# A gated graph network on one core: gathering h instead of messages from step 2 on

## The chip, the cores and the metric

The program runs on one core of a Trainium2 chip. The metric is the device time of one execution in microseconds (us), the median of several runs. The engines are PE (TensorE), DVE (VectorE), ACT (ScalarE), POOL (GpSimd) and SP (SyncE, which issues most of the DMA transfers). Each engine works through its own instructions in order and waits on semaphores.

## The reference

N is 3125 nodes with H = 128 features, and there are 103,125 edges (50,000 in both directions and a loop on each node), sorted by target. Five steps of a gated recurrent unit run over the graph:

```python
h = relu(layernorm(x))
for _ in range(5):
    messages = h[col] @ W_msg.T + b_msg
    agg = segment_sum(messages, row)             # per target node
    gi = agg @ W_ih.T + b_ih                     # parts r, z, n
    gh = h @ W_hh.T + b_hh
    r = sigmoid(i_r + h_r); z = sigmoid(i_z + h_z)
    n = tanh(i_n + r * h_n)
    h = (1 - z) * n + z * h
out = x + h
```

## The kernel before, in words

The first 196 us or so build the adjacency counts: `adj` holds, in float16, for each of 25 chunks of 126 source nodes (NCH, KC; the last chunk has 101) how often each of the 3125 targets is reached. VectorE compares keys (`compare`, L602), TensorE counts (L958), ScalarE stages, and transposing DMAs turn the counts. The first step's messages are made and summed beside this.

After that everything is kept transposed, features on the partitions, with the targets in 7 tiles (NT): six of 504 columns and one of 101. `hT` is h in float32.

A step, for s = 1 to 4 (the prose counts steps from 0, so that s = 1 is "step 2" of the title):

- `messages` (L966, `feature_product`) makes W_msg h for a tile of 504 source nodes, a float32 product, which the trace shows as two matmul records. `hi_part` (ScalarE, L741) rounds it, with the bias added, to float16, and `lo_part` (VectorE, L555) keeps the rest as a second float16. One transposing DMA for each tile (`turn_messages`, L327, on SP) puts both into `msgs`.
- `aggregate(j, k0, k1)` (L1083) sums for target tile j over the chunks k: two float16 matmuls for each chunk (high and low part), 50 for a tile. Sums go to PSUM banks 0 and 1 in turn.
- `evac` (ScalarE, L858) copies the sum to the single buffer `aggT`. It waits until the products of the tile before have read that buffer.
- `gru` (L1046 to L1053) makes six float32 products, in the order r, n (two banks), z.
- `gates`: ScalarE does sigmoid r (L848), sigmoid z (L850) and tanh (L852), VectorE five operations (L644, L647, L650, L653, L655), the last of which writes `hT` and posts `h_ready`.

The order on TensorE at the joint of two steps is: the sums of tile 6, `gru` 5, message product 4; then for the next step the sums of tile 0 over chunks 0 to 5, `gru` 6, more of tile 0 and 1 with message products 5 and 6 between, and from there sums of tile j + 1, `gru` j, message product j - 1. `msgs` has one live copy, so SP holds the transfers of message tiles 0 to 4 (HELD_MSGS) until the sums of tile 6 are done, and then issues them; those of tiles 5 and 6 follow when ready. Buffers `featT`, one for each of the 7 tiles, hold what is to be transposed.

In the last step the message products give way to transposes of the finished h (`out_transpose`, L1057), VectorE adds x (`add_x`, L690) and SP writes the tile out (L381). At the very end: sums of tile 6, `out_transpose` 5, then `gru` 6, then `out_transpose` 6.

Step s = 1 to 3 are a hardware loop in which each engine runs the same instructions three times; step 4 is written out.

Of the kernel before, what the change touches and what calls it, by code (L numbers as in the profile page):

```python
# [5 lines left out]
def gnn_gated_recurrent_kernel(nc, x, src, dst, W_msg, b_msg, W_ih, W_hh, b_ih, b_hh, out):  # L6
# [13 lines left out]
    f32, f16, i32 = mybir.dt.float32, mybir.dt.float16, mybir.dt.int32  # L20
    ALU, ACT, AX = mybir.AluOpType, mybir.ActivationFunctionType, mybir.AxisListType

    N, H = x.shape
# [62 lines left out]
    HELD_MSGS = 5  # L86
    assert KC == GRP * BLK and GRP == PER * BATCH and BATCH * SW[0] <= 512 and len(ROUND_OF) == NBAT
# [8 lines left out]
    with ExitStack() as ctx:  # L96
# [18 lines left out]
        bcol, brz, bnd = cols[:, 0:8], cols[:, 8:10], cols[:, 10:14]  # L115
        bndi = bnd.bitcast(i32)
# [8 lines left out]
        def carve(n, dt=f32):  # L125
# [48 lines left out]
        featT = [msgs[:, NCH * 2 * H + 2 * TQ * P * j:NCH * 2 * H + 2 * (TQ * j + len(CHUNKS[j])) * P]  # L174
                 for j in range(NT)]
# [34 lines left out]
        next_bank = (6, 7, 6, 7, 6)  # L210
        agg0 = [msgs[:, NCH * 2 * H:].bitcast(f32)[:, TW * j:TW * (j + 1)] for j in range(EARLY)]
        agg0.append(aggT[:, 0:WIDTH[EARLY]])
        init_bank = [6] * NT
# [63 lines left out]
        out_written = sem("out_written")  # L277

# [15 lines left out]
        def past(n):  # L294


            return n + 1

# [10 lines left out]
        def _(sp):  # L309
# [42 lines left out]
            with sp.If(fast):  # L352

                sp.wait_ge(agg_done, past(NT))
                for j in range(HELD_MSGS):
                    sp.wait_ge(feat_padded, j + 1)
                    sp.wait_ge(msg_lo, NT + j + 1)
                    turn_messages(j, featT)
                for s in range(1, STEPS - 1):
                    for j in range(HELD_MSGS, NT):  # L360
                        if s == 1:
                            sp.wait_ge(feat_padded, j + 1)
# [9 lines left out]
                for j in range(NT):  # L372
                    sp.wait_ge(msg_turned[j], 16 * STEPS)
                xres = msgs[:, mpart(1, 0, 0):].bitcast(f32).rearrange("p (k f) -> p k f", f=H)
                sp.dma_start(xres[0:KC, 0:FULL], x[0:FULL * KC, :].rearrange("(k p) f -> p k f", p=KC)
                             ).then_inc(x_again, 16)
                sp.dma_start(xres[0:ROWS[-1], FULL], x[FULL * KC:N, :]).then_inc(x_again, 16)
                for j in range(NT):
# [3 lines left out]
                                 xres[0:ROWS[k0], k0:k0 + n, :]).then_inc(out_written, 16)  # L382
                sp.wait_ge(out_written, 16 * NT)
# [26 lines left out]
        def _(pool):  # L410
# [37 lines left out]
            with pool.If(fast):  # L448
                pool.wait_ge(blocks_done, NBAT)
                for j in range(NT):  # L450
                    pool.wait_ge(z_summed, past(min(j + 2, NT - 1)))
# [23 lines left out]
        def _(v):  # L475
# [74 lines left out]
            def lo_part(m, j, bank=6, to=featT):  # L550

                v.wait_ge(msg_hi, m + 1)
                tile = to[j].rearrange("p (k a l) -> p k a l", a=2, l=P)
                rows = ROWS[CHUNKS[j][0]]
                nc.vector.scalar_tensor_tensor(  # L555
                    out=tile[:, :, 1, 0:rows], in0=ps[:, bank, 0:WIDTH[j]].rearrange("p (k l) -> p k l", l=rows),
                    scalar=bcol[:, 7:8], in1=tile[:, :, 0, 0:rows], op0=ALU.add, op1=ALU.subtract).then_inc(msg_lo, 1)
# [81 lines left out]
            def gates(g, cols, w):  # L639

                v.wait_ge(r_ready, past(g + 1))
                v.wait_ge(n_summed, g + 1)
                v.wait_ge(n_ready, past(g))
                nc.vector.scalar_tensor_tensor(out=tS[:, 0:w], in0=psH[:, 0:w], scalar=bcol[:, 5:6], in1=rS[:, 0:w],  # L644
                                               op0=ALU.add, op1=ALU.mult).then_inc(gated, 1)
                v.wait_ge(gated, g + 1)
                nc.vector.tensor_tensor(tS[:, 0:w], psI[:, 0:w], tS[:, 0:w], ALU.add).then_inc(n_arg, 1)  # L647
                v.wait_ge(n_ready, past(g + 1))
                h = hT[:, cols:cols + w]
                nc.vector.tensor_tensor(rS[:, 0:w], h, nS[:, 0:w], ALU.subtract).then_inc(h_minus_n, 1)  # L650
                v.wait_ge(h_minus_n, g + 1)
                v.wait_ge(z_ready, past(g + 1))
                nc.vector.tensor_tensor(rS[:, 0:w], rS[:, 0:w], zS[:, 0:w], ALU.mult).then_inc(z_times, 1)  # L653
                v.wait_ge(z_times, g + 1)
                nc.vector.tensor_tensor(h, rS[:, 0:w], nS[:, 0:w], ALU.add).then_inc(h_ready, 1)  # L655

            with v.If(fast):
                for k in range(NCH - 3, NCH):
                    wait_turned(v, k)

                def first_step():
                    for j in range(NT):
                        gates(j, TW * j, WIDTH[j])
# [558 lines left out]
```

## Time and profile before

| what | value |
|---|---|
| median of 3 runs | 656.48 us (654.93 to 657.81) |
| the profiled execution | 656.9 us |
| its span, first to last instruction | 655.1 us |
| outside the span | 1.8 us |
| PE busy | 603.5 us, 92% of the span |
| DVE busy | 305.7 us, 47% |
| ACT busy | 221.5 us, 34% |
| mean granted TensorE clock | 0.992 of full |

Busy time is the time in which an engine has an instruction in work; neighbours overlap at their ends. The chain that ended last is followed back from the last instruction, each step to what released it. A granted clock of 1.00 is 2.4 GHz, 0.50 is 1.2 GHz.

### The profile page before, as it was taken

To read this page: it belongs to the slowest core of one execution; us is meant where nothing else is said; L and a number is where in the kernel's file an instruction comes from. 1 tells how busy PE (TensorE), PEld (TensorE's weight loads), DVE (VectorE), ACT (ScalarE), POOL (GpSimd) and SP (SyncE) were. 2 spreads that over 40 slices of the span, in tenths; PEclk is the share of its full clock that TensorE was granted. 3 is DMA by queue.
4 is the path that set the end of the run, shared out by engine and by line. 5 is a ranking of instruction groups with operands and counts; after the bars stand their busy time and mean duration, and the time that the engine had idled before them with its cause. 6 is when DMAs were issued, how large, how long until landed. Compare 5 with 4: busy or idle time off the path is not lost.

```text
span 655.1 us, 8335 instructions
## 1 busy us (share of the span) xinstructions
PE 603.5 (92%) x3378; PEld 314.0 (48%) x3378; DVE 305.7 (47%) x488; ACT 221.5 (34%) x409; POOL 29.3 (4%) x36
## 2 busy tenths in 40 slices
PE   2278989998899999999999999999999999999994
PEld 1155555655554444444554444454444455444453
DVE  6979999999935730222250222241222223122224
ACT  0597966666645421111130111131111122111111
POOL 2482000000000000000000000000000000000000
PEclk9999999999999999999999999999999999999996
DMA  5159797778860120000041000031000023300001
GB/s 133 39 114 188 134 164 120 146 145 151 137 117 16 34 52 1 0 1 0 1 81 21 0 0 0 0 64 36 0 0 0 0 57 50 92 1 16 17 16 54
DMA packets 124157, 36.01 MB, mean 55 GB/s; under 512 B 115707, under 2 KB 122906, under 8 KB 124124
## 3 DMA queue, kind: packets, MB, share of 16 engines
q1 hardware_dynamic: 123404, 33.94, 27.4%
q0 software_dynamic: 720, 1.61, 0.9%
q8 instruction: 22, 0.36, 0.2%
q14 instruction: 11, 0.09, 0.0%
HBM read 5.28 MB, written 1.60 MB: 10 GB/s over the span
## 4 chain that ended last, share of the span: by engine, by line
PE 70%; DVE 20%; ACT 5%; issue 2%; DMA 1%; SPq 1%; ACTq 0%; DVEq 0%
PE ps L1083 40%; DVE adj L602 16%; PE ps L1046 4%; PE ps L1053 4%; PE ps L1049 4%; PE ps L1047 4%; PE ps L1050 4%; PE ps L1052 4%; PE ps L966 4%; ACT adj L790 1%; DMA adj<-in_x_dram 1%; PE ps L998 1%; PE ps L958 1%; DVE work L602 1%; ACT msgs L809 1%
## 5 line engine op out<-in xcount | busy, mean ns | idle before, releaser
L1083 PE MATMUL ps<-adj,msgs 126*128 126x504 f16 (+2 forms) x1400 | 270.2, 352 | 0.0
L1083 PEld LDWEIGHTS ps<-adj,msgs 126*128 126x128 f16 (+1 forms) x1400 | 127.0, 98 | 143.9 <-issue 12.8
L644 DVE SCALAR_TENSOR_TENSOR work<-ps,cols,work 128x504 f32<-128x504 f32 (+1 forms) x35 | 23.9, 682 | 285.8 <-ACT work L848 284.8
L602 DVE TENSOR_TENSOR adj<-work,adj 128x3072 f16<-128x3072 f16 (+1 forms) x129 | 138.5, 1144 | 5.3 <-PE ps L958 5.3
L858 ACT ACTIVATE work<-ps,cols 128x504 f32<-128x504 f32 (+1 forms) x28 | 17.7, 633 | 281.9 <-PE ps L1053 250.8
L958 PE MATMUL ps<-adj 128*128 128x150 f16 x972 | 80.8, 222 | 20.6 <-DVE adj L602 15.3
L958 PEld LDWEIGHTS ps<-adj 128*128 128x128 f16 x972 | 63.5, 99 | 63.3 <-DVE adj L602 27.0
L998 PE MATMUL ps<-adj,msgs 126*128 126x504 f16 x288 | 83.9, 375 | 0.0
L809 ACT ACTIVATE msgs<-ps 128x450 f16<-128x450 f32 x132 | 71.7, 550 | 32.8 <-PE ps L958 31.1
L650 DVE TENSOR_TENSOR work<-hT,work 128x504 f32<-128x504 f32 (+1 forms) x35 | 21.8, 624 | 29.1 <-ACT work L852 29.1
L966 PE MATMUL ps<-hT,WmT 128*128 128x504 f32 (+1 forms) x70 | 32.8, 550 | 0.0
L1046 PE MATMUL ps<-hT,WhhT 128*128 128x504 f32 (+1 forms) x70 | 32.6, 547 | 0.0
L1052 PE MATMUL ps<-hT,WhhT 128*128 128x504 f32 (+1 forms) x70 | 32.4, 546 | 0.0
L1049 PE MATMUL ps<-hT,WhhT 128*128 128x504 f32 (+1 forms) x70 | 32.4, 546 | 0.0
L852 ACT ACTIVATE work<-work,cols 128x504 f32<-128x504 f32 (+1 forms) x35 | 23.3, 666 | 24.6 <-DVE work L647 24.6
L848 ACT ACTIVATE work<-ps,cols 128x504 f32<-128x504 f32 (+1 forms) x35 | 22.0, 628 | 22.8 <-DVE hT L655 16.2
L1050 PE MATMUL ps<-work,WihT 128*128 128x504 f32 (+1 forms) x58 | 26.4, 537 | 0.0
L1053 PE MATMUL ps<-work,WihT 128*128 128x504 f32 (+1 forms) x58 | 26.4, 537 | 0.0
L1047 PE MATMUL ps<-work,WihT 128*128 128x504 f32 (+1 forms) x58 | 26.3, 536 | 0.0
L850 ACT ACTIVATE work<-ps,cols 128x504 f32<-128x504 f32 (+1 forms) x35 | 22.2, 634 | 11.2 <-PE ps L1053 11.2
L809 ACT ACTIVATE adj<-ps 128x450 f16<-128x450 f32 x42 | 22.8, 552 | 8.6 <-PE ps L958 8.6
L555 DVE SCALAR_TENSOR_TENSOR msgs<-ps,cols,msgs 128x504 f16<-128x504 f32 (+1 forms) x28 | 19.0, 678 | 12.8 <-ACT msgs L741 12.8
(122 smaller groups left out, 378.4 us busy)
## 6 DMA issues: line engine op xcount, KB each, us to landing
msgs<-in_x_dram SPq DMA_DIRECT2D x1, 1512.0 KB
out_dram<-msgs SPq DMA_DIRECT2D x6, 252.0 KB
msgs<-msgs SPq DMA_TRANSPOSE x28, 3.2
adj<-msgs SPq DMA_TRANSPOSE x19, 6.2
adj<-in_L_gnn_W_ih_dram SPq DMA_DIRECT2D x1, 192.0 KB, 3.0
adj<-in_L_gnn_W_hh_dram SPq DMA_DIRECT2D x1, 192.0 KB, 3.2
adj<-in_dst_dram,adj POOLq DMA_INDIRECT x10, 3.1
msgs<-adj SPq DMA_TRANSPOSE x7, 3.6
```

Of the source, the lines that this page charges most:

```text
L602: ins = nc.vector.tensor_tensor(slot[q][:, at:at + rows * width].rearrange("p (t j d) -> p t j d", t=rows, d=2), key.broadcast_to(shape), ...
L809: nc.scalar.activation(to.rearrange("p h (b c) -> p h b c", c=BLK), blkps[b % 2][:, 0:n, :].rearrange("p b (c h) -> p h b c", h=HB), ACT.C ...
L958: last = nc.tensor.matmul(blkps[b % 2][:, i, low:SW[0]], slot[q][:, (r * NS + t) * P:(r * NS + t + 1) * P], slot[q][:, at:at + SW[0] - low ...
L966: return nc.tensor.matmul(ps[:, bank, 0:WIDTH[j]], WmT[:, :], hT[:, TW * j:TW * j + WIDTH[j]], start=True, stop=final, skip_group_check=no ...
L998: last = nc.tensor.matmul(acc0[j][:, 0:TW], msgs[0:ROWS[k], mpart(0, k, part):mpart(0, k, part) + H], adj[0:ROWS[k], k * RS + TW * j:k * R ...
L1046: nc.tensor.matmul(psR[:, 0:w], WhhT[:, 0, :], h, start=True, stop=False)
L1047: nc.tensor.matmul(psR[:, 0:w], WihT[:, 0, :], src_agg, start=False, stop=True).then_inc(r_summed, 1)
L1049: nc.tensor.matmul(psH[:, 0:w], WhhT[:, 2, :], h, start=True, stop=True)
L1050: nc.tensor.matmul(psI[:, 0:w], WihT[:, 2, :], src_agg, start=True, stop=True).then_inc(n_summed, 1)
L1052: nc.tensor.matmul(psZ[:, 0:w], WhhT[:, 1, :], h, start=True, stop=False)
L1053: nc.tensor.matmul(psZ[:, 0:w], WihT[:, 1, :], src_agg, start=False, stop=True).then_inc(z_summed, 1)
L1083: last = nc.tensor.matmul(bank[:, 0:w], msgs[0:ROWS[k], mpart(0, k, part):mpart(0, k, part) + H], adj[0:ROWS[k], k * RS + TW * j:k * RS + ...
```

## The change

From s = 1 on the sums run over h itself, split in two float16 parts after scaling by 2^12 (H_SCALE), and not over W_msg h + b. What the message product did is moved into the weights: `WihT` is replaced once, after step 0, by W_ih W_msg (one transpose of W_msg, one product of 384 columns), and the message bias comes back as the vector W_ih b_msg (three products of one column, copied to `cdeg`) times the number of edges into each target, its degree. The parts are:

- TensorE loses `messages` and `next_messages`.
- The degrees are summed in s = 1 alone: `sum_chunks` on VectorE adds 24 chunks of `adj` in three groups of eight (21 additions for a tile), `degrees` on TensorE sums over the partitions with four matmuls against ones, and `copy_degrees` on ScalarE stores the result as 16-bit integers.
- In s = 1 to 4 each tile has three more VectorE operations, `add_degrees`, in PSUM: before sigmoid r, on the n part, and before sigmoid z.
- `hi_part` and `lo_part` read `hT` and not PSUM. There are three buffers (RING) and not seven, so tiles 3 and up wait for the transfer that frees theirs. Parts 3 and 4 are made around the gates of tile 5.
- The scratch of the gates is `tS` and not `rS`, and the sums of tiles 0 and 1 are interleaved differently at the joint.
- Step s = 1 is written out; the loop runs over s = 2 and 3.
- The end: `gru` 6 comes ahead of `out_transpose` 5, tile 6 has scratch and a PSUM bank of its own, and x is read tile by tile into `xbuf`.

```diff
@@ sync: the end @@
+                for j in (0, 1, 2, 3, NT - 1):
+                    load_x(j)
                 for j in range(NT):
                     sp.wait_ge(out_added, j + 1)
...
@@ vector @@
+            def add_degrees(gate, bank, j, done):
+                to = in_cells(bank, j)
+                nc.vector.scalar_tensor_tensor(out=to, in0=deg[j], scalar=cdeg[:, gate:gate + 1], in1=to,
+                                               op0=ALU.mult, op1=ALU.add).then_inc(done, 1)
+
+            def tanh_arg(g, j, w, biased, own=None):
+                r, t = (rS, tS) if own is None else (own, own)
+                if biased:
+                    v.wait_ge(r_summed, g + 1)
+                    add_degrees(0, psR, j, r_biased)
+                    v.wait_ge(n_summed, g + 1)
+                    add_degrees(2, psI, j, i_biased)
                 v.wait_ge(r_ready, past(g + 1))
...
+                nc.vector.tensor_tensor(t[:, 0:w], psI[:, 0:w], t[:, 0:w], ALU.add).then_inc(n_arg, 1)
+                if biased:
+                    v.wait_ge(z_summed, past(g + 1))
+                    add_degrees(1, psZ, j, z_biased)
...
+            def sum_chunks(t):
+                w = WIDTH[t]
+                if t >= 1:
+                    v.wait_ge(deg_summed, t)
+                for i in range(1, DEEP):
+                    for q in range(GROUPS):
+                        k = DEEP * q + i
...
+                        nc.vector.tensor_tensor(part_sum[q][0:KC, 0:w], base,
+                                                adj[0:KC, k * RS + TW * t:k * RS + TW * t + w], ALU.add
+                                                ).then_inc(deg_part, 1)
...
+                    if with_degrees:
+                        sum_chunks(0)
+                        v.wait_ge(wc_copied, 2)
+                    for j in range(NT - 2 if last else NT):
+                        if with_degrees:
+                            if j < NT - 1:
+                                sum_chunks(j + 1)
+                            v.wait_ge(deg_ready, j + 1)
                         if last:
-                            if 1 <= j < NT - 1:
+                            gates(g0 + j, j)
+                            if j >= 1:
                                 add_x(j - 1)
...
+                def end_of_last_step():
+                    tanh_arg(g, NT - 2, w, True)
+                    add_x(NT - 3)
+                    old_minus_new(g, a, w)
+                    times_z(g, w)
+                    tanh_arg(g + 1, NT - 1, u, True, r)
+                    next_h(g, a, w)
+                    old_minus_new(g + 1, b, u, r, n)
+                    times_z(g + 1, u, r, z)
+                    next_h(g + 1, b, u, r, n)
+                    add_x(NT - 2)
+                    add_x(NT - 1)
@@ scalar @@
+            def hi_part(s, j):
+                act.wait_ge(h_ready, past(s * NT + j + 1))
+                if j >= RING:
+                    act.wait_ge(msg_turned[j - RING], 16 * (s + 2))
...
+            def gates(g, w, biased=True, beside=None):
+                if biased:
+                    act.wait_ge(r_biased, g - NT + 1)
...
+                act.wait_ge(n_arg, past(g))
+                nc.scalar.activation(rS[:, 0:w], psR[:, 0:w], ACT.Sigmoid, bias=brz[:, 0:1]).then_inc(r_ready, 1)
+                if biased:
+                    act.wait_ge(z_biased, g - NT + 1)
...
                 nc.scalar.activation(zS[:, 0:w], psZ[:, 0:w], ACT.Sigmoid, bias=brz[:, 1:2]).then_inc(z_ready, 1)
+                if beside is not None:
+                    hi_part(beside, RING)
                 act.wait_ge(n_arg, past(g + 1))
@@ tensor @@
+                def degrees(t):
...
+                    pe.wait_ge(deg_part, GROUPS * (DEEP - 1) * (t + 1))
+                    for q in range(GROUPS):
+                        nc.tensor.matmul(ps[:, 7, 0:w], ones16[0:KC, :], part_sum[q][0:KC, 0:w], start=(q == 0), stop=False)
...
                     pe.wait_ge(aggT_ready, past(g0))
                     aggregate(0, 0, 6, fresh)
                     gru(g0 - 1, NT - 1)
-                    aggregate(0, 6, 14, fresh)
-                    pe.wait_ge(h_ready, past(g0 - 1))
-                    messages(g0 + NT - 2, NT - 2)
-                    aggregate(0, 14, 18, fresh)
-                    pe.wait_ge(h_ready, past(g0))
-                    messages(g0 + NT - 1, NT - 1)
-                    aggregate(0, 18, 20, fresh)
+                    aggregate(0, 6, 12, fresh)
                     aggregate(1, 0, 12)
+                    aggregate(0, 12, 20, fresh)
+                    aggregate(1, 12, 20)
                     aggregate(0, 20, NCH, fresh)
...
-                        aggregate(j + 1, 12 if j == 0 else 0, ahead)
+                        aggregate(j + 1, 20 if j == 0 else 0, ahead)
+                        if with_degrees:
+                            degrees(j)
+                            if j == 0:
+                                pe.wait_ge(wc_copied, 1)
                         gru(g0 + j, j)
...
+                    if with_degrees:
+                        degrees(NT - 1)
...
+                gru(STEPS * NT - 1, NT - 1)
                 pe.wait_ge(h_ready, past(STEPS * NT - 1))
+                out_transpose(NT - 2, out_bank[NT - 2])
+                pe.wait_ge(h_ready, past(STEPS * NT))
                 pe.wait_ge(out_added, NT - 2)
-                out_transpose(NT - 2)
-                gru(STEPS * NT - 1, NT - 1)
-                pe.wait_ge(h_ready, past(STEPS * NT))
-                pe.wait_ge(out_added, NT - 1)
                 out_transpose(NT - 1)
```

## Rows read from the trace of the kernel before

**Rows 1.** The page: busy time of the engines, and TensorE in 40 slices.

```profile
PE 603.5 (92%) x3378; PEld 314.0 (48%) x3378; DVE 305.7 (47%) x488; ACT 221.5 (34%) x409; POOL 29.3 (4%) x36
...
PE   2278989998899999999999999999999999999994
```

**Rows 2.** Busy time by stage: stretch, length, engines (instructions), granted clock, DMA.

```profile
195.86:230.50 34.64, 34.64 (x83) 15.42 (x83) 21.41 (x31) 16.65 (x26) 0.69 (x7) 1.00 0.16 30
...
333.80:437.09 103.29, 103.29 (x449) 49.10 (x448) 26.48 (x42) 20.42 (x36) 0.00 (x0) 1.00 0.08 16
...
540.38:645.00 104.62, 101.41 (x459) 49.50 (x456) 30.34 (x48) 19.72 (x34) 0.00 (x0) 1.00 0.14 33
645.00:655.10 10.10, 4.14 (x17) 3.63 (x17) 2.37 (x7) 0.96 (x3) 0.00 (x0) 0.50 0.22 61
```

**Rows 3.** The chain that ended last, 330 to 362: start, us, what.

```profile
332.95 0.84 PE ps L966 x2
333.80 2.55 PE ps L1083 x12
336.35 0.20 PE ps L1046 x2
...
341.07 0.85 PE ps L966 x2
...
343.62 0.38 PE ps L966 x2
343.99 13.61 PE ps L1083 x64
357.60 0.85 PE ps L1046 x2
```

**Rows 4.** Groups by shape on VectorE: busy us, mean ns, idle before.

```profile
L644 DVE SCALAR_TENSOR_TENSOR work<-ps,cols,work 128x504 f32<-128x504 f32 x30 | 22.3, 743 | 284.6 <-ACT work L848 284.6
L650 DVE TENSOR_TENSOR work<-hT,work 128x504 f32<-128x504 f32 x30 | 20.5, 683 | 26.5 <-ACT work L852 26.5
L602 DVE TENSOR_TENSOR work<-work,adj 128x1536 f16<-128x1536 f16 x5 | 4.8, 951 | 0.0
L602 DVE TENSOR_TENSOR work<-work,adj 128x900 f16<-128x900 f16 x5 | 3.1, 621 | 0.0
L602 DVE TENSOR_TENSOR work<-work,adj 128x600 f16<-128x600 f16 x5 | 2.3, 465 | 0.0
```

**Rows 5.** Timeline of VectorE, 160 to 186: start, length of a merged group.

```profile
173.18 1.87 DVE L602 TENSOR_TENSOR work<-work,adj 128x1536 f16<-128x1536 f16 x3
174.96 1.87 DVE L602 TENSOR_TENSOR adj<-work,adj 128x1536 f16<-128x1536 f16 x3
```

**Rows 6.** Timeline, 424 to 468: ScalarE and VectorE behind `gru` 5.

```profile
436.34 0.35 ACT L858 ACTIVATE work<-ps,cols 128x101 f32<-128x101 f32 x1 [4.17 <-PE ps L1053]
436.59 0.67 ACT L848 ACTIVATE work<-ps,cols 128x504 f32<-128x504 f32 x1
...
437.29 0.74 DVE L644 SCALAR_TENSOR_TENSOR work<-ps,cols,work 128x504 f32<-128x504 f32 x1 [2.88 <-ACT work L848]
```

**Rows 7.** The message transposes of one step, 325 to 352.

```profile
L327 SPq DMA_TRANSPOSE msgs<-msgs x7: 1178/1233/1341, 327.8 to 345.1; - x7
...
DMA to landing us min/median/max: 2.3/3.2/4.1
```

**Rows 8.** The chain that ended last, 628 to 655.1.

```profile
634.05 0.68 ACT work L848
...
641.42 0.72 ACT work L852
...
645.03 1.09 PE ps L1057 x4
...
650.81 0.29 DVE msgs L690
```

**Rows 9.** What SP waited for: us in total, times, longest.

```profile
SPq L352 <- DMA out_dram<-msgs: 3.3, 1, 3.3
```

More of the change, by code:

```diff
@@ L209, in gnn_gated_recurrent_kernel @@
         assert EARLY == 6 and NT == 7
-        next_bank = (6, 7, 6, 7, 6)
         agg0 = [msgs[:, NCH * 2 * H:].bitcast(f32)[:, TW * j:TW * (j + 1)] for j in range(EARLY)]
         agg0.append(aggT[:, 0:WIDTH[EARLY]])
+        ends = [aggT[:, 101 * i:101 * (i + 1)] for i in range(1, 4)]
+        out_bank = [6, 6, 6, 6, 6, 7, 6]
+        assert WIDTH[NT - 1] <= 101 and 4 * 101 <= TW
         init_bank = [6] * NT
@@ L277, in gnn_gated_recurrent_kernel @@
         out_written = sem("out_written")
+        ones_ready = sem("ones_ready")
+        wm_turned = sem("wm_turned")
+        wm_natural = sem("wm_natural")
+        wc_summed = sem("wc_summed")
+        wc_copied = sem("wc_copied")
+        deg_part = sem("deg_part")
+        deg_summed = sem("deg_summed")
+        deg_ready = sem("deg_ready")
+        r_biased = sem("r_biased")
+        i_biased = sem("i_biased")
+        z_biased = sem("z_biased")
+        x_tile = [sem(f"x_tile{j}") for j in range(NT)]
+        out_tile = [sem(f"out_tile{j}") for j in range(NT)]
         g_consts = sem("g_consts")
@@ L670, in step @@
                     lo_part(g0 + NT - 1, NT - 1)
-                    for j in range(NT):
-                        gates(g0 + j, TW * j, WIDTH[j])
+                    if with_degrees:
[6 more added lines that the diff above has]
+                            v.wait_ge(deg_ready, j + 1)
@@ L857, in evac, with copy_degrees, gates_and_parts @@
                     act.wait_ge(z_summed, past(g))
-                    nc.scalar.activation(aggT[:, 0:w], bank[:, 0:w], ACT.Identity, scale=invs
+                    nc.scalar.activation(aggT[:, 0:w], bank[:, 0:w], ACT.Copy, scale=1.0 / H_SCALE
                                          ).then_inc(aggT_ready, 1)
+                def copy_degrees(t):
+                    act.wait_ge(deg_summed, t + 1)
+                    nc.scalar.activation(deg[t], in_cells(ps[:, 7, :], t), ACT.Copy).then_inc(deg_ready, 1)
+                def gates_and_parts(s, j, biased):
+                    if j == NT - 2:
+                        gates(s * NT + j, WIDTH[j], biased, beside=s)
+                        hi_part(s, RING + 1)
+                    else:
+                        gates(s * NT + j, WIDTH[j], biased)
+                        if 1 <= j <= RING:
+                            hi_part(s, j - 1)
                 for k in range(NCH - 3, NCH):
@@ L894, in _ @@
                     for j in range(NT):
[L895 removed]
+                        gates(s * NT + j, WIDTH[j], False)
         @block.tensor
```

264 lines of the change are left out of this document (172 added, 92 removed).

## The prediction

> **What bounds the kernel now.** I read the page first, for which engine is full. TensorE is busy 92% of the span, and from slice 12 of 40 on its digits are 9 to the end; VectorE is at 47%, and most of that lies in the first 196 us [rows 1]. Then the stages: in the loop a step lasts 103.29 us and TensorE is busy for all of them, VectorE for 26.5 and ScalarE for 20.4 [rows 2]. So in the steps only what TensorE does, and what it might begin to wait for, counts. The chain of waits over the joint of two steps says the same: matmuls follow matmuls, also at the joint, where a wait would be expected first [rows 3]. The one place with another limit is the end, where TensorE's clock is at 0.50 and the chain runs through single operations on three engines [rows 2, 8].
>
> **What is removed on TensorE.** A message product of 504 columns takes 0.845 us in the chain (0.84 and 0.85). That of tile 5 takes 0.85, that of tile 6 0.38 with the change of weights [rows 3]. Step 0 holds five of the first kind, the joint behind it the two others, and this repeats for s = 1, 2 and 3: 4 x (5 x 0.845 + 0.85 + 0.38) = 21.8 us off the path. Nothing else lies beside them, so this counts in full.
>
> **What is added on TensorE.** The transpose of W_msg takes a quarter of a group of four, 1.09 us at half clock, so at most 0.3 [rows 8]; I take 0.15. The product of 384 columns is 384/504 of 0.845, 0.64. For products of one column the nearest row is a product of 101 columns, 0.20 [rows 3], mostly weight load; three make 0.6, between 0.3 and 1.2. The degrees are four float16 matmuls for a tile. One of 504 columns takes 13.61/64 = 0.213 us [rows 3], so six tiles make 5.1 and the small one 0.2. Sum: 0.15 + 0.64 + 0.6 + 5.3 = 6.7 us. Net so far, 15.1 us gained. The loss of the loop in s = 1 I cost at nothing: step 4 is written out before too and its matmuls stand as close.
>
> **VectorE in s = 1.** This is the step that could turn over. A float16 addition of 504 columns is not in the trace. The nearest rows are the float16 comparisons: 951, 621 and 465 ns for 1536, 900 and 600 columns [rows 4], a line with 0.52 ns for a column, which gives 415 ns for 504 and 206 for 101. Three such instructions last 2.04 us but their groups start 1.78 apart [rows 5], so neighbours overlap by 0.085 each and the additions should stand 0.33 us apart, 0.12 for the small tile. 21 make 6.9 and 2.5 us. If float16 gave nothing, the float32 row holds, 683 ns [rows 4], 0.60 apart: 12.6 us for a tile. Those are the two ends. I take the first, as type, engine and both operands in SBUF are as in that row.
>
> The gates of a tile with the three additions, from inputs that are ready: bias r 0.74 [rows 4] (like L644), sigmoid r 0.67 [rows 6] to 1.5, L644 to 2.2, L647 to 3.0, bias z to 3.6, sigmoid z to 4.3, tanh to 5.0 (0.57 behind it as the two overlap, then 0.72 [rows 8]), three times 0.71 to 7.1. `lo_part` adds 0.7. VectorE's cycle for a tile is 6.9 + 7.1 + 0.7 = 14.7 us; TensorE's is 50 x 0.213 + 0.85 + 6 x 0.845 = 16.6. The copy of the new weights (`wc_copied`) holds `sum_chunks(1)` until shortly ahead of `gru` 0, but `degrees(1)` needs it only 16.6 us later. So TensorE does not wait, with about 1.9 us to spare in each tile.
>
> It waits once, for the last tile. The gates of tile 4 end 7.1 us after `gru` 4, then come 2.5 us of `sum_chunks(6)`: 9.7. TensorE wants it after the sums of tile 6 (2.4), `degrees(5)` (0.85) and `gru` 5 (5.07): 8.3. That is 1.5 us, and the gates of tile 5 start behind it, whose sigmoid z frees the bank that `gru` 6 wants: 0.5 more. 2.0 us.
>
> **The other joints.** Before, message product 4 stood between `gru` 5 and the first sums of the next step. That was the cover for the copy of the tile-6 sum, which waits for `gru` 5 because `aggT` is single and reads the PSUM bank that those sums write. That copy starts 0.1 after `gru` 5 and takes 0.35 [rows 6]; with a semaphore each way I put 0.65 us of wait at the joints 2 to 3 and 3 to 4: 1.3 us. Next is sigmoid z of tile 5. It now waits for bias z, which stands behind L647: copy 0.35, r (starts 0.25 behind the copy), L644 at 0.95 [rows 6], L647, bias z to 3.1, sigmoid z to 3.9. `gru` 6 wants its bank at 0.65 + 2.55 + 0.9 = 4.1 [rows 3]. No cover is left there, but nothing is lost either.
>
> The parts of tiles 3 to 6 become late next. SP issues the first transfer when the sums of tile 6 end, one each 1.2 us, landing 3.2 later [rows 7]. Counted from the end of `gru` 5: high part 3 at 4.1 to 4.7 (its buffer came free long before), low part 3 at 5.5, landed at 8.8. Low part 4 comes behind h of tile 5, at 8.4, landed at 11.7. These are wanted at 12.4 and 14.1. Parts 5 and 6 come behind the gates of tile 6, at 12.5 and 12.9, landed near 16 and 17, and wanted at 19 and 21. Over 2 us are spare for each.
>
> **Step 0.** Without message products a tile takes 5.07 us on TensorE. VectorE and ScalarE must then go round in that: L644, L647, tanh, three operations, low part come to 4.95. Just hidden, at a cost of 0 to 1; I take 0. The additions of the biases in s = 1 to 4 lie beside 10.6 us of sums, and VectorE is idle 74% of a step [rows 2].
>
> **The end.** I count from the end of `gru` 4 in the last step (633.2). Before: sigmoid r at 0.85 (634.05) [rows 8], tanh of tile 5 at 8.2 (641.42), then the copy of the tile-6 sum; transposes of tile 5 at 11.8 (645.03), the last `add_x` 17.6 to 17.9 (650.81), end 21.9. After: the gates of tile 4 end at 7.15 (the z addition ahead of tanh costs 1.4), `add_x(3)` at 7.7, and only then, in VectorE's order, bias r and n of tile 5 (9.1), L644 (9.9), L647 (10.6), bias z (11.3), sigmoid z (12.0), tanh (12.6), the copy (12.8). `gru` 6 starts near 12.95. TensorE has then been idle for 3.4 us; before, it stood still 3.3 us and came back at a clock of 0.50 [rows 2], with which a product of 101 columns goes at half pace. So r is summed at 14.2, n at 15.1, z at 15.9; the two small biases and L644 reach 15.7, L647 16.0, bias z 16.3, then h of tile 5 (`next_h`) 16.9, tile 6 17.8, its transpose 18.6, `add_x(6)` 19.1. That is 1.2 us later than before. Behind it the last write took 3.3 us from issue [rows 9], and now the larger write of tile 5 is issued just ahead on the same queues: 0 to 1.4, I take 0.3. The end loses 1.5 us. Moving `gru` 6 up does not help, since it waits for the copy behind tanh 5 either way.
>
> **The sum.** 21.8 - 6.7 - 2.0 - 1.3 - 1.5 = 10.3 us gained; for small waits that I don't see, such as each hand-over through `wc_copied`, I take off 0.5. That is 9.8. The profiled execution of 656.9 (655.1 of span) becomes 647.1; it lies 0.4 above the median, which becomes 646.7 us.
>
> **Rivals.**
> (a) The additions are not hidden as close as that. Were there no overlap, 415 ns each, VectorE's cycle would be 16.4 of 16.6 us. The lag then does not grow much but never shrinks, and `sum_chunks(6)` takes 4.3: 2 to 4.5 us more, 649 to 651. For it: each addition waits on a semaphore and posts one, as L602 seldom does. Against: rows 5. The Trainium skill, VectorE: DVE Perf Modes, section "The TRN2 errata", says that each instruction with operands in SBUF exposes a fixed cost between instructions, so that many small ones pay it again and again; that would be this case. By the trace part of it overlaps.
> (b) VectorE becomes the bound of s = 1, the case on the other side. If the addition goes one column a cycle, 0.60 apart, its cycle is 12.6 + 7.1 + 0.7 = 20.4 and `degrees(3)`, (4) and (5) each wait some 3.8 us more, and `sum_chunks(6)` comes 3.7 behind: 21 us lost in all, 667 to 668. It turns the sign when the additions are more than about 0.50 us apart. Against it: five shapes of float16 on one line at half the float32 slope. For it: none is an addition, and this one writes onto its own input.
> (c) The new joint costs nothing and the end gains, because the clock stays up or VectorE's order at the end costs less than I count: 2 to 5 us better, 642 to 645.
> (d) Transfers come late at the joints, since two parts now wait for a buffer in the middle of the gates of tile 5. With a spare of 2 us, it needs transfers of over 5 us; the row says 4.1 at most. Each us over costs 3 to 4 in all: 650 to 655.
> (e) The change doesn't do what it says: message products gone from the records but TensorE waits as long. That would need waits in mid-step, where VectorE is idle for 74%: 656.
>
> **How the numbers follow.** Forecast 0.60, (a) 0.15, (b) 0.08, (c) 0.11, (d) 0.04, (e) 0.02. A measurement of this kernel tells about 0.5% (3.3 us) from no change. Faster by over that: the forecast, (a), (c) and half of (d), 0.88; I keep 0.03 of it for what I have not seen, 0.86. Within it: (e) and part of (d), 0.05. Slower: (b) and the rest, 0.09. The range takes (c) and (a) in with the bounds of the small products and of the last write: 641.5 to 652.
>
> **What would show it.** The loop's step falls from 103.3 to about 98.5 us with TensorE busy all but 0.7 of it, and the wait stands ahead of the first sum (on the copy). The s = 1 step takes about 105, with one wait near 1.5 on the last addition of VectorE ahead of `degrees(6)`. The additions show near 415 ns and 0.33 apart; at 680 ns I am wrong, by (b). From the end of `gru` 4 in the last step to the end of the span 23 to 24 us, with a clock of 0.50. The prediction fails first if VectorE's cycle in s = 1 passes 16.6 us.

## The result: 652.5 us, and the profile after

The changed kernel takes 652.51 us (median of 6 runs, 651.71 to 653.15). Beside it the kernel before took 656.72. The ratio is 0.9936, with a 95% interval of 0.9925 to 0.9947: 4.2 us gained, where 9.8 were forecast. The time lies 0.5 us above the upper end of the range.

The page of the changed kernel, its busy line and two of the lines in 40 slices, which answer to [rows 1]:

```profile
PE 591.2 (91%) x3359; PEld 308.1 (47%) x3359; DVE 400.9 (62%) x719; ACT 221.5 (34%) x419; POOL 29.2 (4%) x33
...
PE   2277999998999999999989999999999999999993
...
PEclk9999999999999999999989999999999999999996
```

TensorE is 12.3 us less busy, yet the span fell by only 4.9 us, from 655.1 to 650.2. There is an 8 in the 21st of the 40 slices in both lines, which is 325 to 341 us: TensorE stands still there for a while, and its clock is lower. Busy time by stage of the changed kernel (columns as in [rows 2]) shows where. The rows are step 0, the new weights, s = 1, 2 and 3, the last step to the start of `gru` 4, `gru` 4, and the rest:

```profile
196.44:226.97 30.53, 30.53 (x74) 13.73 (x74) 20.32 (x30) 15.04 (x24) 0.48 (x4) 1.00 0.13 26
226.97:228.18 1.21, 1.21 (x9) 0.90 (x9) 0.00 (x0) 1.17 (x3) 0.00 (x0) 1.00 0.03 7
228.18:335.11 106.93, 103.71 (x463) 49.17 (x462) 79.75 (x204) 21.99 (x41) 0.00 (x0) 1.00 0.09 16
335.11:434.85 99.74, 99.26 (x435) 46.74 (x433) 39.71 (x65) 19.64 (x37) 0.00 (x0) 0.99 0.10 17
434.85:533.39 98.54, 98.13 (x435) 46.61 (x435) 39.42 (x64) 19.24 (x36) 0.00 (x0) 1.00 0.09 17
533.39:620.45 87.06, 87.06 (x373) 41.58 (x374) 32.99 (x54) 14.99 (x27) 0.00 (x0) 1.00 0.15 38
620.45:625.52 5.07, 5.07 (x14) 2.22 (x14) 1.50 (x2) 0.00 (x0) 0.00 (x0) 1.00 0.01 3
625.52:650.20 24.68, 12.74 (x87) 8.65 (x85) 13.73 (x26) 5.52 (x11) 0.00 (x0) 0.76 0.13 35
```

An undisturbed step (434.85 to 533.39) lasts 98.54 us against 103.29 [rows 2], as forecast. Step 0 and the new weights together are 31.74 against the 34.64 of [rows 2]. The stretch s = 1 is 106.93, and s = 2 is 1.2 longer than s = 3. The last product of `gru` 4 ends at 625.35, and from there to the end of the span are 24.85 us, against 21.9 before. What TensorE waited for between 196 and 651 us (total, times, longest):

```profile
PE ps L1239 <- ACT work L1024: 3.1, 1, 3.1
PE ps L1265 <- DVE msgs L780: 2.9, 1, 2.9
PE ps L1250 <- DVE hT L732: 1.0, 1, 1.0
PE ps L1250 <- DVE msgs L824: 0.9, 1, 0.9
PE ps L1278 <- ACT work L1024: 0.9, 2, 0.5
PE ps L1239 <- ACT work L1008: 0.4, 1, 0.4
```

L1239 to L1246 are `gru`, L1265 and L1266 `degrees`, L1278 the sums, L1250 `out_transpose`, L780 the additions of `sum_chunks`, L824 `add_x`, L1024 `evac`, L1008 sigmoid r. The second row is the stop near 335 us. The fifth is the two later joints.

**The additions themselves** have the size that was forecast. Groups by shape on VectorE, 228 to 340 us (busy, mean ns, idle before):

```profile
L780 DVE TENSOR_TENSOR msgs<-msgs,adj 126x504 f16<-126x504 f16 x108 | 36.3, 413 | 0.0
L780 DVE TENSOR_TENSOR msgs<-adj 126x504 f16<-126x504 f16 x18 | 6.5, 416 | 18.6 <-PE ps L1266 18.6
```

413 and 416 ns against 415. But behind the second row stand 18.6 us in which VectorE waited for TensorE's degrees: 10.35 ahead of the first additions that wait, those for tile 1, and 1.9 to 2.5 ahead of each of the next four. That is the spare time that I had forecast for each tile, and VectorE spends it standing still. The timeline of VectorE ahead of the stop shows what it does:

```profile
317.88 1.08 DVE L780 TENSOR_TENSOR msgs<-adj 126x504 f16<-126x504 f16 x3 [1.92 <-PE ps L1266]
318.88 6.05 DVE L780 TENSOR_TENSOR msgs<-msgs,adj 126x504 f16<-126x504 f16 x18
324.85 1.39 DVE L693 SCALAR_TENSOR_TENSOR ps<-msgs,cols,ps 128x504 f32<-128x504 uint16 x2
...
331.23 0.69 DVE L732 TENSOR_TENSOR hT<-work 128x504 f32<-128x504 f32 x1
331.83 0.45 DVE L780 TENSOR_TENSOR msgs<-adj 126x101 f16<-126x101 f16 x3
332.20 2.27 DVE L780 TENSOR_TENSOR msgs<-msgs,adj 126x101 f16<-126x101 f16 x18
```

`part_sum` is one set of buffers. So the additions for tile 5 (6.97 us) begin only when `degrees(4)` has read those for tile 4, and in VectorE's order they stand ahead of the gates of tile 4. Those additions end at 324.9, which is 2.2 us behind the end of `gru` 4 (322.75), and only then do the gates of tile 4 begin. They end 9.2 us behind `gru` 4, and the forecast was 7.1. In mid-step that is hidden. At the end of the step the gates of tile 4 end at 331.9, and the additions for tile 6 follow them. TensorE and the chain of waits there:

```profile
334.26 0.21 DVE msgs L780
334.48 0.14 issue
334.61 0.41 PE ps L1265 x3
335.03 0.09 PE ps L1266
335.11 3.97 PE ps L1278 x12
```

Twelve sums take 3.97 us, against 2.55 in [rows 3]. Two windows of one us each, ahead of and in that group (the number behind POOL's is the granted clock):

```profile
333.00:334.00 1.00, 0.00 (x0) 0.00 (x0) 1.00 (x10) 0.00 (x0) 0.00 (x0) 1.00 0.00 0
...
335.00:336.00 1.00, 1.00 (x5) 0.36 (x4) 0.90 (x3) 0.68 (x1) 0.00 (x0) 0.50 0.00 0
```

Behind 2.9 us without a matmul the clock stood at 0.50, which is 1.2 GHz, until about 338. That is 1.4 us more for those twelve.

**The end** of the changed kernel, the chain's last piece on VectorE, and what SP waited for:

```profile
643.52 0.28 DVE msgs L824
```

```profile
SPq L426 <- DVE msgs L824: 56.5, 5, 15.8
SPq L432 <- DMA out_dram<-msgs: 5.2, 2, 2.9
```

The last `add_x` ends at 643.8, 18.45 us behind the end of `gru` 4 (625.35); the forecast was 19.1. But the span ends 6.4 us behind it, where before it ended 4.0 behind (655.1 less 651.1, [rows 8]). SP waited 5.2 us for two writes, against 3.3 for one [rows 9].

### The profile page after: what moved, and what is told of

It reads as the page before. It is cut to its first block, busy times and chain, and to the rows that moved or that the text cites. A ratio compares the mean times of both kernels' runs of the same rounds, so it can differ in the third digit from the quotient of the medians.

```text
span 650.2 us, 8570 instructions
## 1 busy us (share of the span) xinstructions
PE 591.2 (91%) x3359; PEld 308.1 (47%) x3359; DVE 400.9 (62%) x719; ACT 221.5 (34%) x419; POOL 29.2 (4%) x33
## 4 chain that ended last, share of the span: by engine, by line
PE 67%; DVE 23%; ACT 4%; issue 3%; DMA 2%; DVEq 0%; ACTq 0%
PE ps L1278 40%; DVE adj L653 16%; PE ps L1239 4%; PE ps L1243 4%; PE ps L1240 4%; PE ps L1242 4%; PE ps L1245 4%; PE ps L1246 4%; DVE msgs L780 1%; ACT adj L938 1%; PE ps L1191 1%; DMA adj<-in_dst_dram,adj 1%; DVE work L653 1%; PE ps L1151 1%; DVE adj L638 1%
## 5 line engine op out<-in xcount | busy, mean ns | idle before, releaser
L1278 PE MATMUL ps<-adj,msgs 126*128 126x504 f16 (+2 forms) x1400 | 270.3, 353 | 0.9 <-ACT work L1024 0.9
L1278 PEld LDWEIGHTS ps<-adj,msgs 126*128 126x128 f16 (+1 forms) x1400 | 127.0, 98 | 144.9 <-issue 12.1
L1024 ACT ACTIVATE work<-ps 128x504 f32<-128x504 f32 (+1 forms) x28 | 15.2, 543 | 226.0 <-PE ps L1246 179.9
L693 DVE SCALAR_TENSOR_TENSOR ps<-adj,cols,ps 128x504 f32<-128x504 uint16 x36 | 26.5, 743 | 80.7 <-PE ps L1240 72.2
L708 DVE SCALAR_TENSOR_TENSOR work<-ps,cols,work 128x504 f32<-128x504 f32 (+1 forms) x35 | 23.9, 682 | 49.1 <-ACT work L1008 47.7
L693 DVE SCALAR_TENSOR_TENSOR ps<-msgs,cols,ps 128x504 f32<-128x504 uint16 (+1 forms) x48 | 29.7, 637 | 35.9 <-PE ps L1240 29.8
L1014 ACT ACTIVATE work<-ps,cols 128x504 f32<-128x504 f32 (+1 forms) x34 | 21.8, 642 | 71.7 <-DVE ps L693 56.2
L721 DVE TENSOR_TENSOR work<-hT,work 128x504 f32<-128x504 f32 (+1 forms) x35 | 21.8, 624 | 35.8 <-ACT work L1018 35.7
L780 DVE TENSOR_TENSOR msgs<-msgs,adj 126x504 f16<-126x504 f16 (+1 forms) x126 | 38.5, 383 | 0.0
L1239 PE MATMUL ps<-hT,WhhT 128*128 128x504 f32 (+1 forms) x70 | 32.6, 547 | 3.4 <-ACT work L1024 3.1
L1008 ACT ACTIVATE work<-ps,cols 128x504 f32<-128x504 f32 (+1 forms) x34 | 21.7, 639 | 26.5 <-DVE ps L693 24.0
L1246 PE MATMUL ps<-work,WihT 128*128 128x504 f32 (+1 forms) x58 | 26.4, 537 | 0.0
```

The source lines that it names most:

```text
L693: nc.vector.scalar_tensor_tensor(out=to, in0=deg[j], scalar=cdeg[:, gate:gate + 1], in1=to, op0=ALU.mult, op1=ALU.add).then_inc(done, 1)
L1239: nc.tensor.matmul(psR[:, 0:w], WhhT[:, 0, :], h, start=True, stop=False)
L1246: nc.tensor.matmul(psZ[:, 0:w], WihT[:, 1, :], src_agg, start=False, stop=True).then_inc(z_summed, 1)
L1278: last = nc.tensor.matmul(bank[:, 0:w], msgs[0:ROWS[k], mpart(0, k, part):mpart(0, k, part) + H], adj[0:ROWS[k], k * RS + TW * j:k * RS + ...
```

## The experiments

The step length below is taken between the starts of the block of 88 sums behind `gru` 6. In the changed kernel those stand at 232.06, 340.40, 439.01 and 537.62: s = 1 is 108.34, s = 2 and 3 are 98.61 each, the end 112.58. Theory A is that the loss comes from the late additions for tile 6 and from the last write; the rivals B stand in each expectation. Each ratio is to the kernel before, run beside that experiment (656.94 to 657.09 us there). The changed kernel was not run again beside them, so that differences from its 652.51 are good to some tenths of a us; step lengths and waits are those of one profiled execution each.

**1. The sum of the small tile made early**, behind that of tile 0, into buffers of its own.

```diff
                     if with_degrees:
                         sum_chunks(0)
+                        sum_small()        # tile 6, two groups of twelve, in WmT
...
-                            if j < NT - 1:
+                            if j < NT - 2:
                                 sum_chunks(j + 1)
```

> In step s=1 the additions of the small tile (sum_chunks 6) are made right after those of tile 0, in two groups of twelve and in a buffer of their own (WmT, free by then), and not between the gates of tiles 4 and 5. Theory A (each sum_chunks(j+1) waits for degrees(j) because the three part sums are single, so it stands ahead of the gates of tile j, and the last one holds degrees(6), which stops TensorE for 2.9 us and lets its clock fall to 0.5 for another 1.4 us): both go, step s=1 falls from 106.9 to about 104.2, step s=2 from 99.7 to about 98.9, total 3 to 3.8 us less. Rival B (VectorE is simply too full in s=1, and work moved inside the step changes nothing): the same 106.9 and less than 1 us in all. Rival C (the wait goes, but the clock falls anyway): only 2.5 us, and a granted clock near 0.5 remains around the joint.

649.05 us, ratio 0.9882 [0.9866, 0.9898]. s = 1 is 104.84, 3.5 us less. TensorE at the place of the stop:

```profile
331.03 1.01 PE L1264 MATMUL ps<-work,WihT 128*128 128x504 f32 x2
331.88 0.26 PE L1284 MATMUL ps<-WmT,msgs 126*128 126x101 f16 x2
...
332.53 2.72 PE L1297 MATMUL ps<-adj,msgs 126*128 126x504 f16 x12 [0.35 <-ACT work L1042]
```

`degrees(6)` follows `gru` 5 at once and the twelve sums behind it have full pace. The late additions for tile 6 cost 3.5 us, with the clock that they took along. Rivals B and C of the expectation fall.

**2. The last write in two**, 100 rows and 1 row.

```diff
+                    if j == NT - 1:
+                        sp.dma_start(out[TW * j:N - 1, :], xbuf[j][0:ROWS[k0] - 1, 0, :]).then_inc(out_tile[j], 16)
+                        sp.dma_start(out[N - 1:N, :], xbuf[j][ROWS[k0] - 1:ROWS[k0], 0, :]).then_inc(out_tile[j], 16)
+                        continue
```

> The write of the last output tile, 101 rows in one transfer, is issued as 100 rows and 1 row. Theory A (101 rows, a prime number, all go through one of the 16 DMA engines, as the DMA share of 0.07 near the end suggests, and now queue behind the write of tile 5, so that the span ends 6.4 us after the last addition): with 100 rows spread over several engines the end comes 2.5 to 4 us earlier. Rival B (it is the fixed latency of a write and of its completion): within 0.5 us of the kernel after.

648.87 us, ratio 0.9884 [0.9867, 0.9902]. The end is 109.69, 2.9 us less, and of SP's waits for writes 1.6 are left:

```profile
SPq L436 <- DMA out_dram<-msgs: 1.6, 2, 1.5
```

In the changed kernel the DMA share is 0.07 between 647.5 and 649, about one engine of 16, while the write of 101 rows is the last one out. This agrees with the Trainium skill, DMA: Bandwidth & Descriptors, section "Why a DMA increments its semaphore by 16 and not by 1": a copy goes over the largest number of engines up to 16 that divides its outermost size, by which 101 rows get one engine and 100 rows ten. Behind 645.5 us of experiment 2 no stretch at 0.07 is left; that its 100 rows took ten engines is not shown, since they went out together with the write of tile 5. The same profile holds a second reading. TensorE stood still as long at the end of s = 1, but its clock stayed up (the first row is its timeline, the second a window, each of this run):

```profile
334.76 0.29 PE L1269 MATMUL ps<-msgs 126*128 126x101 f16 x3 [2.86 <-DVE msgs L784]
```

```profile
335.00:337.00 2.00, 2.00 (x12) 0.90 (x10) 1.87 (x4) 0.68 (x1) 0.00 (x0) 1.00 0.00 0
```

s = 1 is 107.38 there, 1.0 less, with no edit to it. Only 1.0 of the clock's 1.4 us comes back, for the z product of tile 6 now stands behind sigmoid z of tile 5. Against the 104.84 of experiment 1 the late additions thus cost 2.5 us with the clock up and 3.5 with it down.

**3. The end in its old order**, all else as changed.

```diff
-                    for j in range(NT - 2 if last else NT):
+                    for j in range(NT):
...
-                end_of_last_step()
+                add_x(NT - 1)
```

> The order of the end is that of the kernel before (out_transpose 5, then gru 6, with the shared scratch and bank 6), all else as changed. Theory A (the new end costs 3 us: its two last writes fall together, which costs 2.4, and its last addition comes 0.6 later): from the start of gru 4 in the last step to the end of the span about 27 to 28.5 us, where the new end has 29.75, so 1.5 to 2.5 us less in all. Rival B (the loss comes from the three additions of the biases, which any order has; the new order itself saves something): 30.5 to 32, 1 to 2 us more in all.

653.05 us, ratio 0.9944 [0.9928, 0.996]; the end is 113.57, 1.0 more. The new order saves a little; it is not what costs, and theory A of the expectation falls. That 1.0 is what is left of two larger parts. With the old order the last `add_x` ends at 646.67, 21.8 us behind `gru` 4, and with the new one 18.45 behind: the new order, with its scratch and bank for tile 6, gains 3.4. But the span here ends 4.0 behind the last `add_x`, as in the kernel before, and SP waits 3.1 us for one write; with the new order it ends 6.4 behind. The write of tile 5 just ahead of the last one gives 2.4 of the 3.4 back. The old order with the additions of the biases is 3.9 us longer up to the last `add_x` than the kernel before (17.9), so those additions are the likely cost; they were not tried alone.

**4. The sums of a step begin with tile 1**, whose bank the copy of the tile-6 sum doesn't read.

```diff
-                    aggregate(0, 0, 6, fresh)
+                    aggregate(1, 0, 6, fresh)
                     gru(g0 - 1, NT - 1)
-                    aggregate(0, 6, 12, fresh)
-                    aggregate(1, 0, 12)
+                    aggregate(1, 6, 12, fresh)
+                    aggregate(0, 0, 12)
```

> At each joint the sums begin with tile 1 (bank 1, whose sum was copied long before) and not with tile 0 (bank 0, in which the sum of tile 6 is still being copied). Theory A (the wait of about 0.6 us ahead of the first sums is for that copy alone): it goes at the joints 2 to 3 and 3 to 4, steps 2 and 3 fall from 99.7 and 98.5 by 0.3 to 0.6 each, as sigmoid z of tile 5 becomes the next wait; 0.5 to 1.2 us in all. Rival B (the wait moves whole to sigmoid z of tile 5, ahead of the z product of tile 6): no change within 0.2 us.

651.87 us, ratio 0.9926 [0.9912, 0.994], and steps of 98.61 as ever. The 0.9 us of waits for `evac` are gone from the profile and this row is new:

```profile
PE ps L1245 <- ACT work L1014: 1.1, 2, 0.5
```

The wait moved to the bank that sigmoid z of tile 5 frees: what is saved ahead of the first sum is given back a few matmuls later, as rival B had it.

**5. The addition for z first**, ahead of L708 and L713.

```diff
                     add_degrees(2, psI, j, i_biased)
+                    v.wait_ge(z_summed, past(g + 1))
+                    add_degrees(1, psZ, j, z_biased)
...
-                    v.wait_ge(z_summed, past(g + 1))
-                    add_degrees(1, psZ, j, z_biased)
```

> The addition on the z part is made right behind that on the n part, ahead of L708 and L713, for every tile of s = 1 to 4. Theory A (placed behind L713 it holds sigmoid z and with it tanh for 1.35 us in each tile, which is hidden in mid-step but not where a tile's gates are on the path; ahead of L708 it fills time in which VectorE waits for sigmoid r): the gates of a tile take 5.7 us and not 7.1; the wait of 2.9 us on the last additions of s = 1 falls to about 1.5, and the end shortens by 2.5 to 3.5 us, since the gates of both last tiles are on it. 4 to 6 us less in all. Rival B (the end is bound by the number of VectorE instructions, and the order inside a tile is of no account): the end shortens by less than 1 us, 1 to 2.5 us in all.

649.11 us, ratio 0.9884 [0.9862, 0.9905]. s = 1 is 107.83, s = 2 and 3 are 98.49 and 98.42, the end is 110.15, 2.4 less. What TensorE waited for:

```profile
PE ps L1238 <- ACT work L1023: 2.2, 1, 2.2
PE ps L1264 <- DVE msgs L779: 1.9, 1, 1.9
```

Each is 0.9 to 1.0 shorter than in the changed kernel: the tanh of a tile no longer stands behind an addition that it doesn't need, while VectorE fills with it a time in which it waited for sigmoid r. The last `add_x` ends at 640.8, 1.5 us sooner behind `gru` 4, and the end another 0.9 sooner behind that. Why the writes took 0.9 less was not tried. The 3.4 us in all lie between theory A (4 to 6) and rival B (1 to 2.5). s = 1 is only 0.5 us shorter, although the stop is 1.0 shorter; the chain behind it and a window around it (the granted clock is the third number from the end) show why:

```profile
333.54 4.36 PE ps L1277 x12
```

```profile
331.00:336.00 5.00, 3.10 (x13) 1.19 (x13) 4.96 (x22) 1.90 (x4) 0.00 (x0) 0.84 0.00 0
```

The clock fell here behind 1.9 us without a matmul, to 0.50 from about 334.4 to 337.8, and the twelve sums took 1.8 us more than at full clock.

**6. Two chains of additions and not three**, the control of the next. The fourth buffer of the next run lies where W_msg and its bias were.

```diff
-                    for i in range(1, DEEP):
-                        for q in range(GROUPS):
-                            k = DEEP * q + i
+                    for i in range(1, 12):
+                        for q in range(2):
+                            k = 12 * q + i
```

> The changed kernel with the chunk sums of a tile kept in two buffers (two chains of eleven additions) and no longer in three (of seven), still one set of buffers for all tiles. It is the control of the run beside it. Both theories: TensorE has one matmul of 504 columns fewer per tile for the degrees (0.21 us, so -1.3 over s = 1), VectorE one addition more per tile (0.3 to 0.4 us, so the gates of tile 4 and the additions for tile 6 end 0.5 to 2 us later relative to TensorE). The block of 88 sums of step 2 stands 107 to 109 us behind that of step 1 (108.34 in the changed kernel), the wait for the last additions is 2.5 to 4.5 us. Median 651 to 653.

650.61 us, ratio 0.9902 [0.9883, 0.992], a little under the 651 to 653 expected; s = 1 is 108.05. The end is 111.15, 1.4 shorter than in the changed kernel with nothing edited in it; SP waits 4.1 us for the two writes there and not 5.2, and I have no reason for it.

**7. The same with two sets of buffers**, one for even and one for odd tiles. This is the step of the prediction that fell, made true.

```diff
-                    if t >= 1:
-                        v.wait_ge(deg_summed, t)
+                    if t >= 2:
+                        v.wait_ge(deg_summed, t - 1)
```

> The changed kernel with two chains of eleven additions per tile as in its control, and a second set of two buffers, used by every second tile, so that the additions for tile j + 1 no longer wait until TensorE has read those of tile j. Theory A (the single set of buffers is what keeps the additions from running ahead, as my prediction took for granted that they would; the prediction's steps are right where they can): VectorE gets ahead during s = 1 until it is a tile ahead, the 18.6 us of waits for the degrees vanish or turn into waits for gates, the wait of TensorE for the last additions is gone or under 0.6, and s = 1 is 3 to 4.5 us shorter than in the control; median 647.5 to 649.5, and at least 3 below the control. Rival B (the additions stand ahead of the gates in VectorE's order in any case, and would be late at the end of the step whatever the buffers are): the wait stays at 2 us or more and the median is within 1 us of the control.

647.26 us, ratio 0.9855 [0.9838, 0.9871], 3.35 under its control. s = 1 is 104.39, 3.7 less, and all else is alike (98.60, 98.61, 111.27). VectorE's waits for the additions, of the control and then of this kernel:

```profile
DVE msgs L783 <- PE ps L1269: 15.9, 5, 9.8
```

```profile
DVE msgs L783 <- ACT cols L1068: 8.0, 1, 8.0
```

The five waits for the degrees are gone; the one left is `wc_copied`. The gates of tile 4 end 6.9 us behind `gru` 4 (328.70 and 321.84), where in the control they end 9.3 behind it, and the forecast was 7.1. TensorE, at the place of the stop:

```profile
331.58 0.25 PE L1268 MATMUL ps<-msgs 126*128 126x101 f16 x2 [1.79 <-DVE msgs L783]
331.67 0.21 PE L1269 MATMUL ps<-adj,msgs 101*128 101x101 f16 x1
331.95 2.72 PE L1281 MATMUL ps<-adj,msgs 126*128 126x504 f16 x12
```

1.8 us of wait instead of 3.0, and the clock stays up. Of the 3.7 us, 1.2 are this wait and 1.7 the clock (the twelve sums took 4.41 us in the control); the rest are two small waits of the control that are gone. Since the clock stayed up behind a longer stop in experiment 2, the 1.7 may be chance in part; the shorter wait and the gates that end 2.4 us sooner are not. Theory A had expected under 0.6, and that was wrong; but 1.8 is what the prediction's own working gives. It had 1.5 for a tile 6 of 21 additions, 2.5 us; here there are 22 in 2.8.

**8. Everything that helped**: experiments 1, 2, 4 and 5 in one kernel.

> All four edits in one kernel: the additions of the small tile early, the last write as 100 rows and 1 row, the sums of a step beginning with tile 1, the z addition ahead. If the losses are separate, as theory A of each says, no wait is left on TensorE from step 0 to gru 4 of the last step, the joints lose nothing (each step s = 2 and 3 takes 98.1 between like points, 98.6 before), and the sum is 3.5 (small tile) + 2.9 (write) + 1 (joints, with both edits) + 3 (end) = 10 to 12.5 us under the kernel after: 640 to 642.5. If they overlap, for instance if the clock or the last write takes back what the others give, 643 to 646.

641.34 us, ratio 0.9761 [0.9747, 0.9775]: 11.2 us under the changed kernel and 15.7 under the kernel before, within the 640 to 642.5 expected where the losses are separate. Windows between the blocks of 88 sums (s = 1, 2, 3, the end):

```profile
231.44:335.34 103.90, 103.54 (x463) 48.99 (x461) 79.75 (x204) 24.20 (x43) 0.00 (x0) 1.00 0.08 15
335.34:433.18 97.84, 97.84 (x435) 46.61 (x434) 39.80 (x63) 19.42 (x35) 0.00 (x0) 1.00 0.10 18
433.18:531.01 97.83, 97.83 (x435) 46.62 (x434) 39.96 (x64) 19.52 (x35) 0.00 (x0) 1.00 0.09 17
531.01:639.50 108.49, 100.43 (x448) 49.91 (x445) 44.75 (x77) 18.02 (x33) 0.00 (x0) 0.95 0.15 38
```

TensorE is busy for all of a step. A step is 0.77 us shorter than in the changed kernel, where experiment 4 alone gave nothing and experiment 5 alone 0.12 and 0.19: with z first, the wait that had replaced the one at the joint is gone too.

**9. The time outside the span** was 1.8 us in the profiled execution before and 2.3 after. Two kernels of before were run, one with 25 semaphores more that nothing uses, one with its step s = 1 written out as in the change.

```diff
+        spare = [sem(f"spare{i}") for i in range(25)]
```

> The kernel before with 25 more semaphores, which nothing uses; the change adds 25 as well. The time outside the span was 1.8 us before and is 2.4 us after. Theory A (the number of semaphores sets part of what lies outside the span): 2.4 here. Rival B (it is the length of the program, or the end with several open writes): 1.8 as before. The span itself as before in either case.

```diff
                 first_step()
-                with v.Fori(1, STEPS - 1) as s:
+                step(1, False)
+                with v.Fori(2, STEPS - 1) as s:
```

> The kernel before with step s = 1 written out and the loop over s = 2 and 3 only, on VectorE, ScalarE and TensorE, as the changed kernel has it. I costed this at nothing. Theory A (a longer program costs time outside the span): 2.2 to 2.4 us outside, the span as before. Rival B: 1.8 outside, and the span as before within its scatter of 1 us. Rival C (instructions of code that runs once come late): gaps on TensorE in s = 1, the span 1 us or more longer.

657.12 (ratio 1.0001 [0.9991, 1.0011]) and 655.92 (0.9993 [0.9981, 1.0004]), both with 1.8 to 1.9 outside the span in all their runs. Every kernel with the change, that of experiment 3 too, has 2.3 to 2.5. So 0.5 us come with the change, and neither of the two causes tried, nor the order of the end, is what brings them. This stays open.

## Why the forecast was right in kind and over twice too large

The profiled execution gained 4.4 us where the sum said 9.8, and the median of 652.5 lies outside the range of 641.5 to 652. By the prediction's parts, forecast and measured change of each against the kernel before:

- **Step 0 and the new weights**: -2.8 and -2.9. The price of the small products and the tile's rhythm of 5.07 us held.
- **A step in mid-loop** (s = 3): -4.8 and -4.75. Its message products and nothing else left; transfers came in time, so rival (d) falls. The joints wait 0.4 to 0.5 us and not 0.65. In experiment 4 the wait went to sigmoid z of tile 5, as the working had it waiting in line.
- **s = 1 and the start of s = 2**: -2.95 and +0.1 together (s = 1 +1.35 and +3.6, s = 2 -4.3 and -3.55). Here is the step that failed: "VectorE's cycle for a tile is 6.9 + 7.1 + 0.7 = 14.7 us ... So TensorE does not wait, with about 1.9 us to spare in each tile", and from it that "the gates of tile 4 end 7.1 us after `gru` 4". The sizes in that sentence are right, and TensorE does not wait in s = 1 until `gru` 5 (0.4 us, for sigmoid r of tile 4). What failed is that the spare time can be used. The diff says `if t >= 1: v.wait_ge(deg_summed, t)`, and I priced the additions as if they ran ahead. They can't with one set of buffers: each tile starts them anew behind `degrees`, ahead of the gates, so the gates of tile 4 end 9.2 us behind `gru` 4 and not 7.1, and TensorE stands still for 2.9 us ahead of the last `degrees`, not 1.5. Experiment 7 gives them room, and the predicted times come out, 6.9 us and a wait of 1.8 with one addition more.
- **The clock** behind that stop was not in the sum at all. It costs 1.4 us in the profiled execution (3.97 less 2.55), and nothing in that of experiment 2. This is why s = 2 gained less than forecast; the 0.5 us that I had put there for sigmoid z did not come, as the slow sums cover it.
- **The last step up to the end of `gru` 4**: -1.2 and -0.9 (91.96 us against 92.82).
- **The end**: +1.5 and +2.95. The order of the operations was right to a fraction: `gru` 6 at 12.7 behind `gru` 4 (forecast 12.95), the last `add_x` at 18.45 (19.1). The term that was mis-sized is the last write behind that of tile 5, "0 to 1.4, I take 0.3"; measured, it is 2.4, and in experiment 3, which keeps the two apart, 0. "Moving `gru` 6 up does not help" was wrong too: experiment 3 shows the new order 3.4 us ahead up to the last `add_x`. Experiment 2 shows that 2.9 us of the end go with the way the 101 rows are written. I had the write's 3.3 us before me [rows 9], and did not ask why 50 KB take so long.
- **Outside the span**: 0 and +0.5, not explained. The stage ahead of 196 us was 0.6 longer in this execution, which is within what the spans of the kernel before differ by among themselves (653.3 to 656.1 in the eleven runs beside experiments 1 to 4).
- **Taken off for what was unseen**: 0.5.

Rival (a) falls: six rows of 18 additions take 6.05 us, 0.33 apart, as the groups of [rows 5] had it. Its time was near the truth for another reason. The Trainium skill's rule beside it, VectorE: DVE Perf Modes, section "The TRN2 errata", has a part that the trace does bear out: the line through the comparisons of [rows 4] has some 150 ns at no columns, and the addition of 504 columns lies on it. But 0.085 of each lie beside the next one, and what remains was in the forecast. Rival (b) falls with the same 413 ns; its own terms, three times 3.8 and 3.7, make 15.1 us and not the 21 that it names. Rival (c) fell at the end and at the joint. Rival (e) does not hold either, though half of the effect was lost: it went into places that a profile names: one wait with the clock behind it, and one write.

## What to carry to other kernels

An engine with time to spare in each cycle only builds up a lead if it has a buffer to put it in; look at which wait its first operation carries before counting its spare time. Then ask for the last item of the row, where nothing follows that hides it, and count the clock with a stop of TensorE of 2 to 3 us: it may fall, and did in five of the seven profiled executions with such a stop at this joint. The last write of a kernel is on the path in full: here 101 rows in one transfer cost 2.9 us more than 100 rows and 1 (experiment 2), and a large write just ahead of it 2.4.

## What the runs showed of the hardware

- A stop of TensorE of 2.9 us was followed by a clock of 0.50 for about 3 us in the changed kernel and in experiments 3 and 4, and so were one of 3.0 us in the control (experiment 6) and one of 1.9 us in experiment 5. The same 2.9 us in experiment 2 were followed by a clock of 1.00, and so were the 1.8 us of experiment 7. The twelve sums took 3.97 to 4.41 us where it fell and 2.55 in the kernel before.
- The same two last writes left SP waiting 5.2 us in the changed kernel and in experiments 1 and 4, and 4.1 to 4.3 in experiments 5, 6 and 7, whose edits don't touch them.
- `scalar_tensor_tensor` with 504 16-bit integers and PSUM for input and output takes 739 ns (L693), as the float32 one of [rows 4] does with 743: the short type gives it nothing.
